# Other banks for the first unit's rows, a store two cycles later, and a second held bank, in a causal attention and feed-forward kernel

### What does this kernel compute?

```python
def _L0_attn_ref(x, Wq, Wkv, Wo, bo):
    q = jnp.dot(x, Wq).reshape(b, t, H, HD).transpose(0, 2, 1, 3)
    kv = jnp.dot(x, Wkv).reshape(b, t, G, 2, HD).transpose(2, 3, 0, 1, 4)
    ...
    scores = jnp.einsum('bhqd,bhkd->bhqk', q, k)
    scores = jnp.where(causal[None, None], -jnp.inf, scores)
    weights = jax.nn.softmax(scores * (1.0 / HD ** 0.5), axis=-1)
    ctx = jnp.einsum('bhqk,bhkd->bhqd', weights, v)
    ctx = ctx.transpose(0, 2, 1, 3).reshape(b, t, d)
    return jnp.dot(ctx, Wo) + bo

def _L0_ffn_ref(x, lora_A, lora_B, W, bias, lora_weights):
    h = jnp.einsum('bsd,nrd->nbsr', x, lora_A)
    coef = (SCALE * lora_weights)[:, None, None]
    lora_out = jnp.einsum('nbsr,nor->bso', h, lora_B * coef)
    base = jnp.einsum('bsd,od->bso', x, W) + bias
    return base + lora_out

x = _layernorm(x + _L0_attn_ref(x, ...), axis=-1)
x = _layernorm(x + _L0_ffn_ref(x, ...), axis=-1)
```

### What was edited?

- The first unit's turned rows are written to banks 3, 4, 7 and 5 instead of 0, 1, 7 and 2, and TensorE turns them behind the second third of the last projection instead of the first third; it waits that they have been copied ahead of the first cycle.
- The store of a projection's parts in DRAM is issued two cycles behind the projection instead of in its cycle.
- The loads of Wo move from cycles 1 and 2 to 2 and 3, those of the low-rank matrices and the biases from 3 to 5, and those of W from 5 and 7 to 5 and 6.
- The planner keeps a list of held banks; a filler next to another takes a free bank, and turned rows are what a following filler may share with.
- The last WE step moves from cycle 17 to 19, and the additions of the residual's bias on GpSimd move to later cycles. GpSimd waits for the split of the first maxima ahead of the last low part.

```diff
@@ -143,7 +143,7 @@
 
 
     STEPS = [(kind, b, 0) for b in range(TB) for kind in ("T1a", "T1b", "T2", "WO", "T3", "FF")]
-    FILL = dict(zip((2, 5, 6, 8, 10, 11, 13, 14, 16, 17), LATER))
+    FILL = dict(zip((2, 5, 6, 8, 10, 11, 13, 14, 16, 19), LATER))
     for n, job in enumerate(STEPS):
         b, k = divmod(n, 6)
         at = ((0, 2, 5, 7, 10, 13) if b < TB - 1 else (0, 1, 3, 6, 9, 11))[k]
@@ -154,9 +154,9 @@
 
     POOL_AT = {c + 1: [("low", PROJ.index(job))] for c, job in FILL.items() if job in PROJ}
     for b in range(TB):
-        POOL_AT.setdefault((19, 22, 24, 25)[b], []).append(("x", b))
+        POOL_AT.setdefault((25, 25, 29, 29)[b], []).append(("x", b))
         POOL_AT.setdefault((16, 19, 22, 24)[b], []).append(("wo", b))
-        POOL_AT.setdefault((29, 29, 31, 32)[b], []).append(("x", TB + b))
+        POOL_AT.setdefault((31, 31, 32, 32)[b], []).append(("x", TB + b))
 
         c = [c for c, job in FILL.items() if job == ("WO", b, 0)][0] + 2
         while on_diagonal(c):
@@ -164,7 +164,7 @@
         POOL_AT.setdefault(c, []).append(("bias", b))
 
 
-    WO_AT, LORA_AT, W_AT, SCALE_AT, X_AT = (1, 2), 3, (5, 7), 8, (8, 10, 13, 16)
+    WO_AT, LORA_AT, W_AT, SCALE_AT, X_AT = (2, 3), 5, (5, 6), 8, (8, 10, 13, 16)
     for c, job in FILL.items():
         if job[0] == "WE":
             POOL_AT.setdefault(c + 3, []).append(("we", job[2]))
@@ -221,7 +221,7 @@
         chunk_bank, chunk_behind, misc_bank, misc_behind = [], [], {}, {}
         user = {bank: None for bank in (*range(MAX_BANKS), MISC)}
         oldest = list(user)
-        held, until = None, -1
+        held = []
 
         def take(bank, who):
             behind, user[bank] = user[bank], who
@@ -231,10 +231,10 @@
 
         def take_misc(job, cyc):
             late = cyc < 0 or cyc >= FIRST[NU - 1] - 8
-            assert not late or held in (None, MISC)
-            misc_bank[job] = held if held is not None else MISC if late else oldest[0]
+            misc_bank[job] = MISC if late else held[0][0] if held and held[0][2] == "rows" else \
+                [bank for bank in oldest if bank not in [b for b, _, _ in held]][0]
             misc_behind[job] = take(misc_bank[job], job)
-            return misc_bank[job], cyc + 1
+            return [h for h in held if h[0] != misc_bank[job]] + [(misc_bank[job], cyc + 1, job[0])]
 
         def take_chunk(n, bank):
             chunk_bank.append(bank)
@@ -242,21 +242,21 @@
 
         for n in range(DUE[0]):
             take_chunk(n, n % MAX_BANKS)
-        held, until = take_misc(("rows", 0, 0), -1)
+        held = take_misc(("rows", 0, 0), -1)
         for cyc in range(NCYC):
-            if cyc > until:
-                held = None
+            held = [h for h in held if cyc <= h[1]]
             for j, lot in enumerate(chunks_of_cycle(cyc)):
                 for n in lot:
-                    take_chunk(n, [bank for bank in oldest if bank != held][0])
+                    take_chunk(n, [bank for bank in oldest if bank not in [b for b, _, _ in held]][0])
                 if cyc in FILL and j == (0 if FILL[cyc][0] in LONG else 1):
-                    held, until = take_misc(FILL[cyc], cyc)
+                    held = take_misc(FILL[cyc], cyc)
             if cyc in ROWS_AT:
-                held, until = take_misc(("rows", ROWS_AT[cyc], 0), cyc)
+                held = take_misc(("rows", ROWS_AT[cyc], 0), cyc)
         return chunk_bank, chunk_behind, misc_bank, misc_behind
 
     LONG = ("Q", "V", "WO", "FF")
     DIRECT_BANKS = (0, 1, MISC, 2)
+    ROW_BANKS = (3, 4, MISC, 5)
     CHUNK_BANK, CHUNK_BEHIND, MISC_BANK, MISC_BEHIND = place_banks()
 
 
@@ -547,8 +547,8 @@
                     sp.dma_start(w_raw[:, c, :], w.rearrange("(c p) n -> p c n", p=P)[:, c, :]).then_inc(w_in, 16)
                 if cyc == FIRST[u] and 1 <= u and u + SLOTS - 1 < NU:
                     load_queries(u + SLOTS - 1)
-                if FILL.get(cyc) in PROJ:
-                    parts_to_dram(PROJ.index(FILL[cyc]))
+                if FILL.get(cyc - 2) in PROJ:
+                    parts_to_dram(PROJ.index(FILL[cyc - 2]))
                 if cyc in ROWS_AT:
                     move_maxima(ROWS_AT[cyc])
                 if cyc - 1 in FILL and FILL[cyc - 1][0] == "FF":
@@ -626,8 +626,9 @@
                 x_low_half(1, c)
                 if c == 1:
                     low_part(2)
-            for n in range(3, PROJ_A):
-                low_part(n)
+            low_part(3)
+            pool.wait_ge(nm_parts, 1)
+            low_part(4)
 
             def split_w(c):
 
@@ -756,7 +757,7 @@
             def direct_rows(j, ready):
 
                 act.wait_ge(nm_turned, j + 1)
-                nc.scalar.activation(QS[ROWS:NROW, 0, j, :], PS[ROWS:NROW, DIRECT_BANKS[j], :], ACT.Copy)\
+                nc.scalar.activation(QS[ROWS:NROW, 0, j, :], PS[ROWS:NROW, ROW_BANKS[j], :], ACT.Copy)\
                     .then_inc(ready, 1)
 
             def evacuate(u, s):
@@ -1051,14 +1052,15 @@
                         dve_job(n)
                     for k in chunks_of_job(n, part):
                         chunk_max(k)
+                    if JOBS[n] == ("V", 1, 0) and part == 0:
+                        for j in (1, 3):
+                            dve.wait_ge(nm_turned, j + 1)
+                            nc.vector.tensor_copy(QS[ROWS:NROW, 0, j, :], PS[ROWS:NROW, ROW_BANKS[j], :])\
+                                .then_inc(odd_rows, 1)
                 if JOBS[n] == ("V", 0, 0):
                     for j in (1, 3):
                         dve.wait_ge(moved, 2 + j)
                         nc.vector.tensor_copy(QS[0:ROWS, 0, j, :], PS[0:ROWS, DIRECT_BANKS[j], :]).then_inc(moved_dve, 1)
-                if JOBS[n] == ("K", 1, 0):
-                    for j in (1, 3):
-                        dve.wait_ge(nm_turned, j + 1)
-                        nc.vector.tensor_copy(QS[ROWS:NROW, 0, j, :], PS[ROWS:NROW, DIRECT_BANKS[j], :])                            .then_inc(odd_rows, 1)
 
             for cyc in range(NCYC):
                 kind, b, _ = job = FILL.get(cyc - 1, ("", 0, 0))
@@ -1161,10 +1163,11 @@
             def direct_rows():
 
                 pe.wait_ge(nm_parts, 1)
-                pe.wait_ge(max_read, UNIT_CHUNKS[1])
+                for job in (("VT", 0, 0), ("Q", 0, 2), ("K", 1, 0)):
+                    pe.wait_ge(*freed(job))
                 for j in range(REP):
                     for qb in range(TB):
-                        last = nc.tensor.matmul(PS[ROWS:NROW, DIRECT_BANKS[j], qb * P:(qb + 1) * P],
+                        last = nc.tensor.matmul(PS[ROWS:NROW, ROW_BANKS[j], qb * P:(qb + 1) * P],
                                                 NMP[:, 0, qb, :, j], ident_bf[:, :], start=True, stop=True)
                     last.then_inc(nm_turned, 1)
 
@@ -1271,16 +1274,10 @@
             for n in range(NJOB_A):
                 for part in range(3):
                     pe_job(n, part)
-                    if JOBS[n] == ("V", 1, 0):
-                        if part == 0:
-                            direct_rows()
-                            continue
-                        if part == 1:
-                            rows_moved()
-                            for k in chunks_of_job(n, 0):
-                                chunk_scores(k)
                     for k in chunks_of_job(n, part):
                         chunk_scores(k)
+                    if JOBS[n] == ("V", 1, 0) and part == 1:
+                        direct_rows()
                 if JOBS[n] == ("Q", 0, 0):
                     direct_keys()
                 if JOBS[n] == ("V", 0, 0):
@@ -1345,7 +1342,9 @@
                                  start=True, stop=True).then_inc(scores, 1)
 
             for cyc, (u, _, _) in enumerate(CYCLES):
-                if u and cyc == FIRST[u]:
+                if cyc == 0:
+                    rows_moved()
+                elif cyc == FIRST[u]:
                     pe.wait_ge(nm_in, 16 * NPART * u)
                 for j, lot in enumerate(chunks_of_cycle(cyc)):
                     for n in lot:
```

### Where does the old version spend its time?

How to read it: one execution, slowest core, us unless ns; L and a number is a source line. 1 busy time by engine, 2 the same in 40 slices (tenths; PEclk the granted TensorE clock), 3 DMA queues, 4 the chain that set the end, 5 groups by cost and what they waited for, 6 DMA issues and landing times.

```text
span 353.9 us, 7328 instructions
## 1 busy us (share of the span) xinstructions
PE 328.9 (93%) x2532; PEld 174.9 (49%) x2532; DVE 257.4 (73%) x786; ACT 220.2 (62%) x418; POOL 135.3 (38%) x268
## 2 busy tenths in 40 slices
PE   6996979599898899999999999999999999999993
PEld 2664544345444344445454454554544545458882
DVE  3467768558786888998888988889789881127664
ACT  5653537265563877775876767758668586972341
POOL 8955114134252678543511214122122212420643
PEclk9999889979999999999999999999999999999999
DMA  7786581716323331101002010000000000000002
GB/s 222 266 139 180 133 166 52 216 45 168 120 81 104 108 91 49 44 2 47 1 3 74 3 48 2 3 0 31 4 0 3 0 32 3 0 3 31 0 30 89
DMA packets 15563, 22.96 MB, mean 65 GB/s; under 512 B 1972, under 2 KB 9480, under 8 KB 15528
## 3 DMA queue, kind: packets, MB, share of 16 engines
q1 hardware_dynamic: 15528, 22.51, 22.9%
HBM read 16.29 MB, written 6.03 MB: 63 GB/s over the span
## 4 chain that ended last, share of the span: by engine, by line
PE 77%; DVE 5%; POOL 5%; issue 5%; ACT 4%; DMA 2%; SPq 2%; POOLq 0%; DVEq 0%; ACTq 0%
PE PS L1187 19%; PE PS L1321 18%; PE PS L1126 17%; PE PS L1343 15%; PE PS L1241 2%; ACT PB L855 2%; PE PS L1233 2%; DVE scrap L914 2%; DMA QS<-NMR 2%; POOL KS L617 1%; PE PS L1220 1%; DVE MX L907 1%; PE PS L1135 1%; PE PS L1143 1%; DVE MX L914 1%
## 5 line engine op out<-in xcount | busy, mean ns | idle before, releaser
L855 ACT ACTIVATE PB<-PS 128x512 f32<-128x512 f32 x288 | 155.0, 601 | 66.0 <-PE PS L1343 64.7
L914 DVE CUSTOM_DVE_ANT_0 scrap<-PS,mask 128x128 bf16<-128x128 f32 (+3 forms) x256 | 111.7, 487 | 29.1 <-PE PS L1126 28.8
L1343 PE MATMUL PS<-QS,KS 99*128 99x512 bf16 x288 | 107.5, 385 | 5.1 <-DMA QS<-NMR 4.5
L1126 PE MATMUL PS<-KS,QS 96*128 96x512 bf16 (+3 forms) x384 | 109.2, 334 | 2.1 <-DVE RAW L963 0.8
L695 POOL TENSOR_SCALAR_AFFINE_SELECT PB<-PB 128x256 f32<-128x256 f32 (+1 forms) x96 | 46.3, 483 | 122.2 <-ACT PB L855 119.0
L907 DVE TENSOR_REDUCE MX<-PS 128x1 f32<-128x512 f32 x128 | 82.1, 684 | 13.4 <-PE PS L1126 12.7
L1321 PE MATMUL PS<-PB,VX 128*32 128x256 f32 (+1 forms) x1280 | 79.3, 365 | 0.6 <-ACT PB L855 0.3
L1126 PEld LDWEIGHTS PS<-KS,QS 96*128 96x128 bf16 x384 | 32.9, 99 | 50.6 <-issue 13.4
L1321 PEld LDWEIGHTS PS<-PB,VX 128*32 128x32 f32 x1280 | 33.6, 109 | 42.2 <-issue 19.0
L1187 PE MATMUL PS<-XT,WQ 128*128 128x512 f32 x144 | 45.6, 444 | 4.8 <-DVE RAW L963 2.3
L1343 PEld LDWEIGHTS PS<-QS,KS 99*128 99x128 bf16 x288 | 27.7, 98 | 35.5 <-ACT PB L855 8.3
(11 more groups left out here) (92 smaller groups left out, 270.1 us busy)
## 6 DMA issues: line engine op xcount, KB each, us to landing
scr_q<-parts SPq DMA_DIRECT2D x8, 384.0 KB, 3.0
QS<-scr_q SPq DMA_DIRECT2D x15, 192.0 KB, 3.1
X<-in_L_attn_x_turned_dram SPq DMA_DIRECT2D x8, 256.0 KB, 6.0
X<-in_L_attn_x_dram SPq DMA_DIRECT2D x8, 256.0 KB, 3.0
out_dram<-TC SPq DMA_DIRECT2D x8, 256.0 KB, 2.0
QS<-scr_q SPq DMA_DIRECT2D x15, 128.0 KB, 3.1
RAW<-in_L_attn_Wo_dram SPq DMA_DIRECT2D x2, 512.0 KB, 4.6
RAW<-in_L_ffn_W_dram SPq DMA_DIRECT2D x2, 512.0 KB, 5.4
```

The source lines that it names most:

```text
L855: nc.scalar.activation(PB[:, cyc % NP_BUF, k, :], PS[:, score_bank(e), :], ACT.Exp, scale=SCALE)\
L914: last = nc.vector.tensor_tensor_reduce(out=scrap[:, n % 2, (j - j0) * width:(j - j0 + 1) * width], in0=bank[:, j - j0, :], in1=mask[:, HT ...
L1126: last = nc.tensor.matmul(PS[:, CHUNK_BANK[n], k * width:(k + 1) * width], QS[0:ROWS, u % SLOTS, j, qb * P:(qb + 1) * P], KS[0:ROWS, g, k0 ...
L1343: nc.tensor.matmul(PS[:, score_bank(e), :], KS[0:NROW, u % G, kb * P:(kb + 1) * P], QS[0:NROW, u % SLOTS, heads[0]:heads[-1] + 1, s * HQ + ...
```

### What were the times without the change?

| what | before |
|---|---|
| time, median of 3 runs | 354.26 us (353.04 to 354.80) |
| profiled execution, its own time | 355.65 us |
| its span | 353.9 us |
| TensorE matmul busy | 328.9 us (93%) |
| VectorE busy | 257.4 us (73%) |
| ScalarE busy | 220.2 us (62%) |
| GpSimd busy | 135.3 us (38%) |
| mean granted clock of TensorE | 0.979 |

### What was predicted before the run?

TensorE was taken to set the pace in the first third and to be busy over nine tenths of the time behind it. Gains of 2.0, 5.8 and 2.3 us sum to 10.1; less 2 us gives 346.3 us, range 342.5 to 350.5.

### What happened to the run time?

Change in run time: -3.1%.

The kernel takes 342.26 us (median of four runs, 341.98 to 343.14) beside 353.65 us before in the same four rounds (351.19 to 354.80). The ratio is 0.9691, with a 95% interval from 0.9634 to 0.9748: 11 us, or 3.1%, faster.

What follows compares the result with a forecast made beforehand.

Steps and rivals of the forecast that it cites:

- The first unit's maxima: TensorE's 2.81 us pause until VectorE splits the first maxima: V and chunk work moves in, some slow clock vanishes; 2.0 us.
- The third unit's rows: Rows issued behind a store and 1 MB of constants: the 4.50 us wait and about 1.3 us slow matmuls go; 5.8 us.
- The projections behind WE steps: Projections following a WE step wait for VectorE to read the bank both use; another bank removes that, 2.3 us.
- The 2 us taken off: Deduction from the summed gains: VectorE partly paces chunks, a second held bank leaves them two, moved weights load behind rows.
- The way to the other side: Chunks with two banks cost 0.6 us at each of ten filler steps, queries load late; near 356 us; slower: chance 0.03.

### Why was the prediction right, and where its sizes were off?

The forecast was 346.3 us (342.5 to 350.5), about 8.1 us less than the 354.26 us of the kernel before. (354.26 less 8.1 is 346.2; the stated time is 0.1 us off its own sum.) The median came to 342.26 us beside 353.65 us for the kernel before in the same rounds, 3.1% or 11 us faster (ratio 0.9691, 0.9634 to 0.9748). That is 0.2 us under the lower end of the range; the ratio put on the 354.26 us that the forecast started from gives 343.3 us, just inside.

The main cause is that TensorE, which sets the pace, lost pauses at three places in the first 136 us of the span. It waited 2.81 us for the first unit's maxima, now 0.47; 4.50 us for the transfer of the third unit's maxima, now not at all; and 3.1 us for PSUM banks held by WE steps (a WE step multiplies a quarter of the low-rank product, which VectorE then adds to W), now not at all. Put into the kernel before one at a time, the first unit's part (other banks for its rows, turned a third of a projection later, and GpSimd's wait for the split) gave 2.5 us, the later store of the projections' parts 4.7 us or the later loads of weights 3.8 us, and the planner's list of held banks 1.7 us, so the transfer is the largest. In the two profiles TensorE's idle time fell from 25.0 to 17.0 us, and its busy time from 328.9 to 323.8 us with the same matmuls, since the slices at half clock behind the pauses are gone. What this clock is worth in the median is not shown: with the first pause of the kernel before filled by matmuls of zeros, the clock stayed at 1.00 behind it, and the time was 353.58 us beside 353.56.

**The first unit's maxima: right in kind, mis-sized.** The prediction took 2.0 us, from 1.7 us of V's matmuls and a chunk that move into the pause and some 0.8 us of slow clock, of which it kept only some. The first unit's part alone gave 2.5 us, and from VectorE's reduction of the first maxima to the second unit's turned rows it took 10.59 us instead of 14.13, 3.5 us less. Two things were missed. First, the prediction said that the split itself ends no sooner, and it does: the cast of 16 columns took 1.06 us before and 0.17 after, because GpSimd's subtraction of 512 columns, which began 0.12 us ahead of it, now waits for the split. With only this wait taken out of the changed kernel the cast took 1.06 us again, and the stretch 0.88 us more. The Trainium skill, page "SBUF — State Buffer", "Practical consequences", says that a VectorE cast can run in a mode that takes the pair of ports that VectorE shares with GpSimd, and that the instruction that comes first then keeps the pair to its end while the other stands still. The trace agrees, as the cast began behind the subtraction and both ended within 0.03 us of each other; that this cast ran in such a mode no run shows. With the clock held up by the zero matmuls the stretch took 12.72 us; so, as an estimate from these differences, 0.9 us of the 3.5 are the cast, some 1.3 the clock and some 1.3 the moved work. Second, in the kernel before the clock was low again at 48 to 53 us, behind the pause of 1.79 us for the second unit's maxima, and the stretch up to the third unit's turned rows was 1.6 us longer than in the changed kernel. That pause is still there in the changed kernel (1.80 us), but the clock holds. What decides this is not settled, and it is not shown that the first unit's part does: with the first pause filled the clock still fell behind the second one, and with only the loads moved, which leaves the first pause at 2.80 us, it held, and the stretch took 11.66 us as in the changed kernel (11.68).

**The third unit's rows: right in kind, an upper size.** The prediction was that the queue, held up by a store, sends 1 MB of constants right ahead of the rows, that the wait of 4.5 us goes whole and with it 1.3 us of slow matmuls, 5.8 in all. (It counts seven other loads between the store and the rows; the trace has eight, five of constants and three of queries.) The later store alone gave 4.7 us (ratio 0.9867), the other loads alone 3.8 us (0.9893), and each alone took the whole wait away; the stretch fell by 6.3 us between the two profiles. The profile of before showed a long case of this wait: with the planner's list alone, which leaves this place as it was, the wait was 3.0 us and no slow clock followed, and with only the first pause filled it was 3.5 us.

**The projections behind WE steps: right in kind, slightly mis-sized.** The prediction had 2.3 us. The waits that the bank made are 3.1 us with the 0.8 us that stood ahead of a chunk, and the stretch from the fourth to the ninth unit's turned rows gained 3.3 us. But with the planner's list the part behind the ninth unit's rows is 0.8 us longer, 0.6 us of it in new waits for chunks' maxima, so 2.5 us stay. With the list alone the time fell by 1.7 us (ratio 0.9952), as two WE steps next to each other left the chunks two banks, and 0.9 us of waits for maxima came there. In the changed kernel, where the last step stands two cycles later, a wait of 0.2 us is all that came; that the later cycle does it is likely, but it was not run by itself.

**The 2 us taken off: too much.** They were meant for chunks paced by VectorE, two banks left, and loads behind the rows. What was given back in the changed kernel is the 0.8 us just named and one wait of 0.4 us for rows. The parts also help each other, which the prediction did not count: alone they gave 2.5, 4.7 and 1.7 us, 8.9 in sum, and together 11. One such help is seen: the first unit's part alone gave 2.5 us though its own stretch gained 3.5, since TensorE came sooner to the second unit's scores and waited 1.19 us for rows that stood behind 0.5 MB of Wo; with the loads of Wo behind the rows that wait is not there. So it is in part luck that the 10.1 us before this deduction lie so near to the 11 measured: a first term that was too small, a second that was too large, and this help, which was not in the sum.

**The way to the other side** (0.6 us at each of ten filler steps, and queries loaded late) did not come: all waits for chunks' maxima behind 80 us make 1.6 us, against 1.0 before, and TensorE waits for no loaded queries.

### What carries over to other kernels?

A pause of the engine that sets the pace may have a slow clock behind it, but keeping the clock up in one such place by idle work moved nothing in the median here. Price a transfer's wait with what the same queue is told to move just ahead: small, urgent transfers want no bulk load released right before them, and either moving the load or unblocking the queue sooner does it. Where one part of a change brings the pacing engine sooner to a later wait, its gain alone is less than its gain beside the part that removes that wait. One profile may be a long case of a variable wait, so a gain read from it is an upper size until the medians confirm it.

### What did the runs show of the hardware?

- A VectorE cast of 128x16 took 1.06 us beside a GpSimd subtraction of 128x512 (1.15 us) and 0.17 us without it.
- The granted clock fell to 0.50 in the slices behind a pause of TensorE of only 1.79 us in the kernel before and in four of the six experiments (0.50 to 0.52 in the lowest slice of 48 to 52 us), and stayed at 1.00 behind the same pause in the changed kernel and in the two others. A pause of 3.0 us at 68 to 71 us (with the planner's list alone) was followed by 1.00, one of 2.60 us up to 66.71 (with the first unit's part alone) by 0.50.
- Three transfers of 4 KB, issued from 63.59 us on right behind 1 MB of constants and 0.4 MB of queries, kept TensorE waiting for 4.50 us up to 71.67, 8.1 us after their issue began; in the changed kernel, issued ahead of the constants, they had landed by their first use, 5.8 us after their issue began.
- The kernel before ran from 349.88 to 355.72 us over 30 runs beside the experiments, with a mean granted clock from 0.993 to 0.980; the changed one from 341.98 to 343.14 us.
